# Gate weights through DRAM and a multiply on POOL, with the expert matmuls grouped by tile form, in a fused language-model tower

**Profile.** The page is one execution under the profiler, slowest core; times in us unless marked ns, Lnnn a source line. Parts: engine busy times, 40 slices in busy tenths (PEclk is TensorE's granted clock), DMA queues, the critical chain, the costliest instruction groups (busy, mean ns, idle before and its releaser), DMA issues.

```text
span 1605.9 us, 27216 instructions
## 1 busy us (share of the span) xinstructions
PE 1414.9 (88%) x8658; PEld 659.0 (41%) x8720; DVE 1121.5 (70%) x2380; ACT 810.9 (50%) x1227; POOL 668.2 (42%) x1245
## 2 busy tenths in 40 slices
PE   0556777999999999999999999999999999999988
PEld 0233353434444444534444444435344444433322
DVE  2326657777777777787777777877777777857454
ACT  0332526465564738374655638283745647363532
POOL 4457374626354453536364444535263424321000
PEclk9756878999999999999999999999999999999989
DMA  4002020202020020302020200202020201111000
GB/s 116 7 7 51 2 51 2 52 9 52 3 52 7 26 31 8 51 8 51 8 48 4 49 8 15 43 8 51 8 51 1 51 2 32 21 30 25 7 7 7
DMA packets 39910, 42.61 MB, mean 27 GB/s; under 512 B 23040, under 2 KB 33664, under 8 KB 38272
## 3 DMA queue, kind: packets, MB, share of 16 engines
q1 hardware_dynamic: 35760, 37.71, 10.2%
q0 software_dynamic: 4096, 4.20, 3.3%
HBM read 27.87 MB, written 14.02 MB: 26 GB/s over the span
## 4 chain that ended last, share of the span: by engine, by line
PE 67%; ACT 13%; DVE 7%; issue 7%; POOL 3%; DMA 1%; SPq 1%; ACTq 0%; DVEq 0%; POOLq 0%
PE psum L408 61%; PE psum L414 4%; ACT pr L766 3%; ACT L800 2%; DVE nm L1015 2%; ACT sl L800 1%; ACT L687 1%; PE psum L492 1%; ACT L692 1%; ACT ab L692 1%; DVE hh L1140 1%; DMA ks<-kscr 1%; DVE hc L977 1%; ACT stT L714 1%; DVE mt L971 1%
## 5 line engine op out<-in xcount | busy, mean ns | idle before, releaser
L800 ACT ACTIVATE sl<-psum 128x1024 f32<-128x1024 f32 x192 | 196.1, 1021 | 282.4 <-PE psum L408 282.1
L1140 DVE TENSOR_TENSOR hh<-psum,sl 128x1024 f32<-128x1024 f32 x192 | 234.2, 1220 | 82.2 <-PE psum L408 52.4
L1015 DVE TENSOR_REDUCE nm<-psum 128x1 f32<-128x384 f32 (+3 forms) x384 | 214.5, 596 | 105.2 <-PE psum L408 104.2
L408 PE MATMUL psum<-xg,w 64*128 64x512 f32 (+2 forms) x1152 | 240.6, 582 | 2.3 <-DVE hh L1140 2.3
L408 PE MATMUL psum<-xh,w 64*128 64x512 f32 x768 | 217.7, 635 | 7.0 <-ACT sl L800 7.0
L408 PE MATMUL psum<-hh,w 128*64 128x512 f32 x768 | 207.0, 625 | 0.4 <-DVE hh L1140 0.4
L766 ACT ACTIVATE pr<-psum 128x512 f32<-128x512 f32 (+1 forms) x352 | 172.1, 563 | 67.1 <-PE psum L408 67.1
L408 PE MATMUL psum<-maskb,identb 128*128 128x128 bf16 x1024 | 198.6, 224 | 5.2 <-issue 2.7
L408 PE MATMUL psum<-qs,ks 128*128 128x256 bf16 (+3 forms) x482 | 115.6, 304 | 29.9 <-ACT pr L766 19.3
L1181 POOL DMA_INDIRECT x<-in_table,idxc x128 | 123.0, 961 | 40.3 <-issue 38.1
L1133 DVE TENSOR_TENSOR xg<-psum,xh 128x512 f32<-128x512 f32 x128 | 86.2, 684 | 75.4 <-PE psum L408 75.4
(11 more groups left out here) (225 smaller groups left out, 2400.1 us busy)
## 6 DMA issues: line engine op xcount, KB each, us to landing
qs<-qscr SPq DMA_DIRECT2D x32, 256.0 KB
qscr<-qp SPq DMA_DIRECT2D x16, 384.0 KB, 2.5
qs<-qscr SPq DMA_DIRECT2D x32, 128.0 KB
out<-ot SPq DMA_DIRECT2D x32, 128.0 KB, 2.0
kscr<-kp SPq DMA_DIRECT2D x16, 192.0 KB, 2.7
ks<-kscr SPq DMA_DIRECT2D x16, 192.0 KB
x<-in_table,idxc POOLq DMA_INDIRECT x128
ks<-kscr SPq DMA_DIRECT2D x16, 128.0 KB
```

Of the source, the lines that this page charges most:

```text
L408: return pe.matmul(out, lhsT, rhs, start=start, stop=stop, **k)
L800: act.activation(sl[:, u % 2, :, :], h1pair, ACT.Silu).then_inc(s["silu"], 1)
L1015: dve.tensor_reduce(out=nm[:, t, b * NH + h:b * NH + h + m], in_=sring[u % 2][:, 0:m * w].rearrange("p (h w) -> p h w", w=w), axis=AX, op= ...
L1140: tt(out=hh[:, k % 2, :, :], in0=h3pair, in1=sl[:, k % 2, :, :], op=ALU.mult).then_inc(s["hh"], 1)
```

**Old kernel.**

| | before |
|---|---|
| time, median of 3 runs | 1609.85 us (1609.79 to 1610.95) |
| the profiled execution: its time, its span | 1607.67 us, 1605.9 us |
| busy in the span: TensorE, VectorE, ScalarE, POOL | 1414.9, 1121.5, 810.9, 668.2 us |
| busy in the stretch 500 to 1000 us: TensorE, VectorE, ScalarE, POOL | 475.38, 386.89, 294.38, 224.34 us |
| busy in the stretch 1500 to 1605 us (drain): the same | 92.10, 50.98, 36.13, 3.45 us |
| granted clock, 500 to 1000 us; 100 to 200 us | 1.00; 0.67 |
| VectorE multiply `xg<-psum,xh`, x128 | 86.2 us, mean 684 ns |
| landing of the stores `out`, `qscr`, `kscr` | 2.0, 2.5, 2.7 us |
| DMA: moved, mean rate | 42.61 MB, 27 GB/s |

**Computes.**

```python
flat = _rmsnorm(x, ln2_w).reshape(-1, Cx)
probs = softmax(flat @ router_w.T)
tp, ti = top_k(probs, 2)
tp = tp / (sum(tp) + 1e-09)
weights = sum(tp[..., None] * one_hot(ti, 8), axis=1)      # tokens x 8
out = 0
for e in range(8):
    hh = silu(flat @ w1[e].T) * (flat @ w3[e].T)           # 170 wide
    out = out + weights[:, e:e+1] * (hh @ w2[e].T)
return x + out
```

**Modification.** The weights of a token are no longer cut into bf16 pieces. They are transposed as float32 (four transposes in place of eight), stored to a DRAM scratch `wscr` of 16 rows by 512 tokens, and loaded from there by transfers that repeat one row onto 64 partitions, straight into the tile `xg`; POOL then multiplies `xh` into it in place. The matmuls with `sele`, their PSUM tenancy and VectorE's multiply are gone.

The mixed chunk of two experts' rests comes first in its group of three, in place of last, and loses its extra one-column matmul. The first matmul of chunk k+1 (`up`) now stands in the step c ahead of the third matrix's matmul of chunk k, and the step d holds only `down`. The matmuls of the memory stage that use partitions 0 to 63 and 64 to 127 (m2 with m3, m4 with m5) alternate with each other. Several waits of TensorE on one semaphore are merged into one (`behind`). The four written orders are new.

```diff
...
-        wp = sb("wp", [P, G, PIECES, NE], bf16)
-        wT = sb("wT", [P, 2, T], bf16)
+        wT = sb("wT", [2 * NE, T])
...
+        wscr = dram("wscr", [2, NE, T], f32)
...
-        ORDER = ("x0 b38 m0 d0 g1 b39 c0 m1 g2 b5 a32 x1 d1 m2 m3 c1 m4 x2 a33 c2 d2 x3 x4 m5 b40 c3 d3 x5 m6 b41 "
-            "g3 a34 g4 c4 d4 g7 b6 b7 b8 m18 f0 m19 b9 a35 b10 c5 b11 d5 m7 b12 a36 x6 c6 b13 m8 d6 b42 x7 c7 "
-            "m11 b14 b15 m9 b16 b17 m10 a37 d7 b18 g8 c8 b19 g9 d8 e0 e1 b20 c9 g5 m12 b21 d9 b43 b22 c10 m13 "
-            "g18 g17 g6 g10 d10 c11 e2 d11 c22 g19 g11 b23 e7 e8 e11 g12 g13 c23 q0 b24 b25 e12 a38 b26 q1 "
-            "m14 g14 b27 q2 g15 q3 b28 e3 b29 m15 b30 m16 g16 e4 h0 m17 q4 b31").split()
-
-        READ_ACT = ("m0 b38 d0 m1 g1 b39 b5 b40 b41 d1 d2 d3 g4 a34 d4 g7 d5 m7 a36 m8 m11 d6 m10 m12 d7 g8 g9 d8 e0 "
-            "g5 g18 d9 g17 b22 m15 g10 d10 e1 g19 e7 c22 b23 b24 g12 b25 q0 b26 b27 g14 b28 b29 e3 b30 h0 b31").split()
-
-        READ_DVE = ("x0 g1 c0 x1 a32 m2 m3 c1 x2 g2 m4 a33 c2 m5 x3 x4 c3 m6 m18 m19 x5 c4 b6 b7 b8 b9 b10 a35 b11 c5 "
-            "b12 x6 a37 c6 b13 x7 b14 b15 c7 m9 b16 m12 b17 m13 b18 b19 c8 m14 b20 c9 b21 b43 m15 c10 m16 g6 "
-            "c11 e2 m17 g11 e8 c23 g13 e11 e12 e4 q1 q2 g15 q3 g16").split()
-
-        READ_POOL = ("b38 b39 b40 b41 g2 g3 m5 f0 b42 a37 a38 m13 m14 m16 m17 q2 g15 q4 g16").split()
+        ORDER = ("x0 m0 m1 b38 b39 a32 g1 m2 a33 b5 b40 c0 a34 g2 m3 x1 c1 m4 x2 c2 x3 d1 d2 a35 c3 d3 a36 c4 m5 "
+            "d4 m6 x4 g3 m18 g4 m19 b41 c5 b6 b7 g7 b8 d5 b9 m7 b10 m8 b11 c6 b12 m11 b13 m9 d6 b42 b14 m10 "
+            "b15 c7 b16 x5 b17 g8 d7 b18 e0 c8 a37 b19 x6 g9 d8 b20 g5 b21 e1 c9 b43 d9 g18 g17 e2 x7 g6 b22 "
+            "c10 e7 d10 c11 e8 m12 q0 f0 d11 c22 g10 m13 q1 g19 b23 g11 q2 e11 e12 b24 b25 m14 g12 b26 q3 b27 "
+            "g13 g14 e3 c23 q4 g15 m15 b28 m16 g16 b29 m17 b30 h0 e4 b31 a38").split()
+
+        READ_ACT = ("m0 b38 m1 b39 g1 c0 b5 b40 a34 b41 c1 c2 c3 c4 g4 g7 c5 a36 m7 c6 m8 m11 m10 m12 c7 g8 e0 g9 c8 "
+            "g5 c9 g18 m15 g17 g10 b22 c10 e1 e7 g19 q0 c22 b23 b24 g12 b25 b26 g14 b27 e3 b28 b29 b30 b31 h0").split()
+
+        READ_DVE = ("g1 a32 m2 a33 c0 m3 c1 g2 c2 m4 m5 a35 c3 c4 m6 m18 m19 b6 b7 c5 b8 b9 b10 a37 b11 b12 b13 m9 "
+            "m12 c6 b14 b15 m13 b16 b17 c7 b18 m14 c8 b19 b20 b21 m15 b43 m16 c9 e2 c10 m17 c11 g6 e8 e11 g11 "
+            "g13 e12 q1 q2 q3 c23 g15 g16 e4").split()
+
+        READ_POOL = ("x0 x1 b38 b39 b40 b41 x2 x3 g2 g3 m5 x4 x5 b42 x6 f0 a37 a38 m13 x7 m14 m16 m17 g15 q2 g16 q4").split()
...
-                    **{f"x{e}": [("xg", e + 1)] for e in range(NE)})
-        TENANTS = [step for step in ORDER if step in READ]
+                    e0=[("xf", 1)], e2=[("lg", 1)], e3=[("wT", 1)], c23=[("ot", 1)])
+        TWIN = dict(m2="m3", m4="m5")
+        TENANTS = [x for step in ORDER if step in READ and step not in TWIN.values()
+                   for x in (step, TWIN.get(step)) if x]
...
-                2: [("h0", f"d{NCH - 2}")], 3: [("h0", f"d{NCH - 2}")],
+                2: [("h0", f"c{NCH - 2}")], 3: [("h0", f"c{NCH - 2}")],
...
+                    if step == "e3":
+                        sp.wait_ge(s["wT"], upto("wT", n))
+                        if later(n):
+                            for e in range(NE):
+                                sp.wait_ge(s[f"wb{e}"], full(f"wb{e}", n - 1))
+                        sp.dma_start(wscr.rearrange("b e t -> (b e) t"), wT[:, :]).then_inc(s["w_out"], 16)
+                    if step[0] == "x":
+
+                        k = int(step[1:])
+                        if k == 0:
+                            sp.wait_ge(s["w_out"], full("w_out", n))
+                        if k == 0 and later(n):
+                            sp.wait_ge(s["pe_h3"], full("pe_h3", n - 1))
+                        if k >= RING:
+                            sp.wait_ge(s["pe_h3"], upto("pe_h3", n, 3 * ((k - RING) // 2) + 3))
+                        for b in range(2):
+                            sp.dma_start(xg[D * b:D * b + D, k % RING, :],
+                                         wscr[b, k, :].partition_broadcast(D)).then_inc(s[f"wb{k}"], 16)
...
+                    if step in TWIN:
+                        pair = (misc, banks[BANK[TWIN[step]]])
...
-                    if step in ("m2", "m3"):
-                        b = k - 2
+                    if step == "m2":
                         for t in range(NT):
-                            last = mm(misc[:, t * P:(t + 1) * P], kT[D * b:D * b + D, t * P:(t + 1) * P],
-                                      qT[D * b:D * b + D, t * P:(t + 1) * P])
-                        done(step, last)
-                    if step in ("m4", "m5"):
-                        if step == "m4":
-                            pe.wait_ge(s["ktok"], upto("ktok", n))
-                            pe.wait_ge(s["utok"], upto("utok", n))
-                        par = k - 4
-                        for q in range(NT - par):
-                            last = mm(misc[:, q * P:(q + 1) * P], utok[L * par:L * par + L, q, :],
-                                      ktok[L * par:L * par + L, q, :])
-                        done(step, last)
+                            for b in range(2):
+                                if t == 0 and b:
+                                    for name, value in before(TWIN[step], BANK[TWIN[step]], it, stages):
+                                        pe.wait_ge(s[name], value)
+                                last = mm(pair[b][:, t * P:(t + 1) * P], kT[D * b:D * b + D, t * P:(t + 1) * P],
+                                          qT[D * b:D * b + D, t * P:(t + 1) * P])
+                                if t == NT - 1:
+                                    done(step, last)
+                    if step == "m4":
+                        pe.wait_ge(s["ktok"], upto("ktok", n))
+                        pe.wait_ge(s["utok"], upto("utok", n))
+                        for q in range(NT):
+                            for par in range(2 if q else 1):
+                                r = q - par
+                                if q == 1 and par:
+                                    for name, value in before(TWIN[step], BANK[TWIN[step]], it, stages):
+                                        pe.wait_ge(s[name], value)
+                                last = mm(pair[par][:, r * P:(r + 1) * P], utok[L * par:L * par + L, r, :],
+                                          ktok[L * par:L * par + L, r, :])
+                                if q == NT - 1:
+                                    done(step, last)
...
-                    if c == "x":
-
-                        pe.wait_ge(s["wT"], upto("wT", n))
-                        for b in range(2):
-                            last = mm(misc[D * b:D * b + D, :], sele[0:PIECES * NE, k * D:(k + 1) * D],
-                                      wT[0:PIECES * NE, b, :])
-                        done(step, last)
                     if step == "e3":
-                        pe.wait_ge(s["wp"], full("wp", n))
-                        for g in range(G):
-                            col = (g % 2) * T + (g // 2) * P
-                            last = pe.transpose(misc[:, :].bitcast(bf16)[0:PIECES * NE, col:col + P],
-                                                wp[:, g, :, :].rearrange("p a b -> p (a b)"), identb[:, :])
+                        pe.wait_ge(s["r_dve"], full("r_dve", n))
+                        for t in range(NT):
+                            last = pe.transpose(misc[0:2 * NE, t * P:(t + 1) * P],
+                                                lg[:, 13, 2 * t:2 * t + 2, :].rearrange("p b e -> p (b e)"), ident[:, :])
                         done(step, last)
                     if c == "c" and k < NCH:
                         if k == 0:
-                            for bank in (4, 5, 7):
-                                for name, value in before(step, bank, it, stages):
-                                    pe.wait_ge(s[name], value)
+                            for name, value in behind(step, (4, 5, 7), it, stages):
+                                pe.wait_ge(s[name], value)
+                        pair, part = k // 3, k % 3
+                        if part == 0:
+                            pe.wait_ge(s["xg"], upto("xg", n, 2 * pair + 2))
+                        if part == 0 and k:
+                            pe.wait_ge(s["hh"], upto("hh", n, k))
+                        if k + 1 < NCH:
+                            up(n, k + 1)
+                        if part:
+                            pe.wait_ge(s["hh"], upto("hh", n, k))
+                            for b in range(2):
+                                last = mm(h3pair[:, b, :], w3[D * b:D * b + D, k, :],
+                                          xg[D * b:D * b + D, (2 * pair + part - 1) % RING, :])
                         else:
-                            pe.wait_ge(s["hh"], upto("hh", n, k))
```

(104 more changed lines are left out.)

22 lines of the change are left out of this document (8 added, 14 removed).

**Estimate beforehand.** The order of TensorE's work was taken to set the time: 1610 - 77 taken off + 17 added = 1550 us, put at 1543 as TensorE's idle may shrink; range 1500 to 1590, faster with 0.9.

**Effect.** New time over old: 0.9704, so faster.

The changed kernel takes 1562.56 us (median of 4 runs, 1560.07 to 1566.14) against 1610.40 us of the kernel before (4 runs, 1609.79 to 1611.17): a ratio of 0.9704, 95% interval 0.968 to 0.9729, 48 us faster. The profiled execution has a span of 1563.1 us.

The account below looks back on a forecast made before the run.

Parts of the forecast that it names:

- What leaves TensorE: TensorE's queue, 16 batch pairs: matmul work removed comes off the time nearly in full, together 77 us.
- the one-hot matmuls: Two gain matmuls per expert leave TensorE, 0.33 us each time, 42 us over 16 pairs.
- the one-column ones: The one-column matmul before each mixed chunk goes, 1.33 us a group against 1.06, 17 us saved.
- changes of form: Expert matmul pairs following one of their own form take 0.97 us instead of 1.06; at most 17 us, 10 counted.
- the memory matmuls: Interleaving m2/m3 and m4/m5 uses both row halves at once, about 0.5 us a pair, 8 us saved.
- POOL has room, and VectorE loses as much: POOL gets 8 multiplies a pair, 10 us in a period of about 75; VectorE loses as much.
- all new waits of the loop: POOL's new multiplies ahead of subtractions feeding query and key transfers, with other new waits: 10 us given back.
- The trip through DRAM: Weights' store and broadcast load, 2.5 us each, hide in the loop but cost about 7 us in the last iteration.
- Idle may shrink under the new order: TensorE's remaining idle may shrink under the new order, taking the sum from 1550 to 1543 us.
- The grouping as work taken off one by one: Expert matmuls on TensorE: the one-column term of 17 us and form-change term of 10 us each come off the time.
- The other way out: In-order POOL and transfer queues delay first experts' features or query/key pieces some 6 us in 16 periods, 1640 us; slower 0.07.

**Why the prediction was right, and where its sum was off.**

The forecast was 1543 us, faster than 1610; the kernel takes 1562.6 us, 48 us faster, within the stated range. Direction and limit were right. In the sum several terms were off, some of them against each other.

**The main cause.** TensorE's work in its written order bounds the kernel (busy 475 of 500 us in the steady stretch before, 471 after), and the change takes 81 us of busy time from it (1414.9 to 1333.6 us); 38 us of that come back as idle time (191.0 to 229.5). By runs with the gating left out of both kernels: the old gate route cost 35.9 us (1611.4 to 1575.5), the new one costs 25.8 (1536.8 to 1562.6), and the rest of the change, compared without gating, brings 38.7 (1575.5 to 1536.8). So a net 10 us come from moving the gate weights and nearly 39 from the rest together: the grouped expert matmuls, the alternating memory matmuls, the simpler preparation of the weights and the new orders.

**What leaves TensorE: the total right, its terms not all.** The forecast took off 77 us (42 for the one-hot matmuls, 17 for the one-column ones, 10 for changes of form, 8 for the memory matmuls), and the busy time fell by 81. In ten full periods the one-hot matmuls held TensorE for 25.4 us, which is 41 for all 16 pairs by estimate, as forecast; without them and VectorE's multiply the kernel took 35.9 us less. The expert matmuls lost 19.0 us in ten periods, 30 for 16 pairs by estimate, against 27; a mixed group went from 1.33 to 1.01 us. The memory matmuls lost 11.9 us, 19 for 16 pairs by estimate, against 8: no row had given the 0.5 us a pair of the forecast, and it was less than half of the 1.2 us measured. That the total came so close is partly luck, as these three make 90 us, more than the busy time lost; other groups hold TensorE longer under the new order, such as `wv,hnT` with 10.4 us in place of 8.4 in ten periods.

**POOL has room, and VectorE loses as much: the step that failed.** POOL had the room (its busy time went from 668 to 824 us of 1563). VectorE was to lose 10 us in a period of 75. The table before had only 86.2 us of multiplies for 16 pairs, 5.4 us a pair, and a full period is 89 us long. With the splitting of the weights some 100 us of work left VectorE, and its busy time fell by 20 us, because other operations stretch while POOL multiplies: six state updates take 4.06 us in place of 2.28, and an output copy 1083 ns in place of 422. Behind the updates the score maxima come late and TensorE waits, 9.6 us in ten full periods. With POOL's multiplies but without the transfers the kernel took 1558.0 us, against 1536.8 with neither: these multiplies cost 21 us. How much of that goes through the stretched operations, and how much through POOL's own later steps and the clock, stays open. The forecast had given 10 us for all new waits of the loop, and had looked for them in the order of POOL's queue ahead of the query and key transfers. TensorE does not wait for those transfers in a full period.

**The trip through DRAM: the size about right.** The forecast was 7 us, in the last iteration only. There TensorE waits 5.59 us for the first weighted features, and the pairs behind run at the granted clock of 0.52. Taking the transfers away saved 4.5 us, hardly more than the noise, and not by this wait alone: 2.54 us of it remain for another engine, and a wait ahead of it grows by 2.8 us.

**Idle may shrink under the new order: wrong in the sum.** Seven us were taken off for this, and idle grew by 38. Without gating, the changed kernel does have less idle than the one before in the ten full periods (38.8 to 35.5 us), but it has 10 us more ahead of them (123.2 to 133.4) and 5 more behind (29.4 to 34.4). Most of the rest of the growth comes with the new gate route. The largest new wait is 2.0 us in each full period, with and without gating, for ScalarE's copy of the attention input, which stands behind the router's exponential, a logarithm and their two table loads. Removing the wait by a swap did not give it back: the kernel with that copy first took 1586.0 us, as TensorE then waited 3.4 us for the attention exponentials and ran at a granted clock of 0.50 to 0.73 behind it in most periods.

**The grouping as work taken off one by one.** The forecast added the terms of the grouping as if each came off the time. The expert grouping alone, put into the kernel before without gating and in its old orders, took 20 us of busy time from TensorE and made the kernel 34 us slower (1575.5 to 1609.7), since TensorE idled 57 us more. Only together with the new orders does it belong to a gain. How the gain in time divides between the orders and the alternating matmuls stays open. So does the price of the old route inside the new orders: a kernel with the one-hot matmuls back on TensorE took 1719.0 us, but its places in the orders were poor and it decides nothing.

The other way out, 1640 us through in-order steps of POOL and the transfer queue that hold back experts' features or query and key pieces in every period, did not come about.

**What to carry to other kernels.**

Moving an elementwise operation from VectorE to POOL frees VectorE only as far as its remaining operations do not stretch beside POOL's. Here it gave back 20 of 100 us; the operations that stretched had two SBUF inputs or one, and those that read PSUM kept their time. Before counting the gain, look which VectorE operations would run beside it and which engine waits for them. In a kernel where five engines follow written orders, price a regrouping together with its order: the same matmul grouping cost 34 us in one set of orders and belonged to a gain of 39 us in another. A wait removed from the limiting engine need not show in the time, when the engine it waited for stays full up to the next wait.

**What the runs showed of the hardware that I had not expected.**

- Operations of VectorE on tiny tiles stretch beside POOL too: a `tensor_scalar` on 128x8 (`st<-st`) with one SBUF input has a mean of 1072 ns in the changed kernel and 228 ns without gating.
- Behind an idle time of 3.4 us in TensorE the granted clock fell in 11 of 12 cases, to 0.50 at the lowest, and matmuls of 1.1 us took 2.0; behind an idle time of 2.0 us it fell in 6 of 12 (0.79 and 0.65 in the two stretches from 852 to 858 us). In ten periods the longer wait cost about 9 us of busy time beside 9 us of idle.
- A table load of ScalarE is 1.28 us, and the next activation starts 0.01 us behind it. The Trainium skill ("ScalarE: Activation LUTs", What ACT_TABLE_LOAD costs) has 1283 ns for the load, which agrees, and a drain of about 1380 ns on top, which these timelines do not show: 862.88 to 864.17 holds the load alone, right behind the activation that ends at 862.86.
- 33.5 MB more of broadcast loads (128 KB each, landing in 3.2 us, median) cost the kernel 4.5 us or less of 1562.6, as the kernel without them also had shorter multiplies on POOL (1080 in place of 1296 ns).
